# Four convolutions of the first group on one engine, with two images' attention among them

## The chip, the cores and the metric

One core of a Trainium2 chip runs the whole program. TensorE (PE) multiplies matrices; VectorE (DVE), ScalarE (ACT) and GpSimd (POOL) work on tiles of 128 partitions; SyncE (SP) issues the DMAs. The metric is the time of one execution on the device, in microseconds, lower is better.

## The reference, cut to what matters

Sixteen images of 3 x 256 x 256 are turned to gray, convolved with two 3x3 Scharr kernels, and the absolute values are added. With a class token in front this gives 257 tokens of 256 numbers for each image. One attention layer and one soft mixture of eight experts follow.

```python
gray = einsum('bchw,c->bhw', x, (0.2989, 0.587, 0.114))
edges = conv(gray, scharr, padding='SAME')            # two 3x3 kernels
edge = abs(edges).sum(axis=1) / 2
h = concatenate([cls_tok, edge], axis=1)              # 16 x 257 x 256
h = h + attention(layernorm(h), WQ, WK, WV)           # a score equal to 0, or above the diagonal, is masked
h = h + soft_moe(layernorm(h), slot_embeds, w1, b1, w2, b2)
```

## The kernel before, in words

The 16 images are worked in four groups of four (`G = 4`). A group goes through its attention, the dispatch to the slots (`disp_...`), the eight experts (`hidden`, `expert_out`) and the combination (`comb_...`). Convolution and first statistics of the next group are spread over the expert phase of the group before, on DVE. Only the first group has nothing to hide behind, and the change is about it.

There is no scheduler. Each engine's instructions stand in a list written by hand, and run in that order; semaphores (`wait_ge`, `then_inc`) tie the lists together. An instruction that waits holds back all behind it on its engine.

An image lies on 128 partitions, two rows (r = 0, 1) on each. Products in full precision are made of three matmuls of a high and a low part (`mm3`, lines 528 to 530); a high part is rounded by ACT (line 1011) and a low part taken by DVE (`lo`, line 1418).

The first stage, up to the attention, holds these things:

- Loads in SP's order: image 0 (`x_p`), `taps`, image 1 (`xrow`), the class token, `wq_n`, `wk_n`, `wv_n`, `sn_n` (the slot embeddings, 1 MB), `b1_n` and three rows of scales. Ten of them count up `const_loaded`, and PE (before line 559), ACT (before line 1039) and DVE (before line 1505) wait for all ten. SP then loads images 2 and 3, and shifts rows of `gray` by a partition with four DMAs an image (`load_halo`, lines 372 to 375).
- Setup: PE makes the product of the query and key weights (line 559) and transposes weights, slot embeddings and class token (line 533). ACT squares the slot embeddings (line 1039) and takes roots; DVE scales them (`sn_n`, line 1524). Then the class token's own attention and logits are worked out (`cf`, `hcls_b`, `yc`), since they are the same for all images. For these logits PE makes both 1024 columns on 128 partitions and, with 48 matmuls of two columns, their transposed form for `lclsT`.
- Images 0 and 2 are convolved on PE (`conv(s, k, r)`, line 547): for output k and row r nine matmuls whose stationary matrix is a shifted diagonal of one tap (`wmat`, 18 matrices, line 1509) add up in a PSUM bank. A matmul of fp32 data shows as two instructions. ACT takes absolute values, DVE adds both outputs (`pe_edge_sum`, line 1480) and makes statistics (`edge_stats`, lines 1485 to 1490).
- Images 1 and 3 are convolved on DVE (`conv_tap`, lines 1463 and 1465), nine taps for each of the two outputs, from `gray` with its halo.
- The calls of `conv` and of `conv_tap` are spread between the setup steps on their engines.

`attention_first`, in the lists of PE, ACT and DVE, comes next: for each image b normalised tokens (`attn_xhat`), their transposes (`attn_xT`, split by `attn_front`), `attn_g`, `attn_v`, `attn_scores`, the mask, the exp, `attn_pT` and `attn_out`. It begins only when all four images are ready. In its loop the front of image b + 2 and g and v of image b + 1 are made beside the scores of image b. Then the dispatch starts.

Of the kernel before, what the change touches and what calls it, by code (L numbers as in the profile page):

```python
# [5 lines left out]
def vit_tower(  # L6
# [56 lines left out]
    with ctx:  # L63
# [6 lines left out]
        def phase(*specs):  # L70

            with ExitStack() as s:
# [13 lines left out]
        taps = keep("taps", [P, 18])  # L86
        vcls_b = keep("vcls_b", [P, D])
# [14 lines left out]
        wide_id, wmat, gray_p, first_p, x_p, acc_s = phase(  # L102
            ("wide_id", [P, P + 2], f32), ("wmat", [P, 18, P + 2], f32), ("gray_p", [P, 2, R, XW], f32),
            ("first_p", [P, 2, R * D], f32), ("x_p", [P, CH, R * D], f32), ("acc_s", [P, 2, 2, R * D], f32))
# [43 lines left out]
        wq_n, wk_n, wv_n, sn_n, b1_n, sgam, gg, clsrow, junk, ssq, snorm, srin, cst, cmv, cve, csq, csc, \  # L148
            xc, xc_hi, xc_lo, gc_hi, gc_lo, cf, yc_hi, yc_lo, cmax, cnegm, csumc, cexpT = phase(
                ("wq_n", [P, C, D], f32), ("wk_n", [P, C, D], f32), ("wv_n", [P, C, D], f32),  # L150
                ("sn_n", [P, E, D], f32), ("b1_n", [E * J, P], f32), ("sgam", [P, C], f32),
                ("gg", [P, C], f32), ("clsrow", [P, D], f32), ("junk", [P, M], f32),
                ("ssq", [P, E], f32), ("snorm", [P, E], f32), ("srin", [P, E], f32),
                ("cst", [P, 2, 6], f32), ("cmv", [P, 2, 2], f32), ("cve", [P, 4], f32),
                ("csq", [P, 4], f32), ("csc", [P, 8], f32),
                ("xc", [P, D], f32), ("xc_hi", [P, C, P], f32r), ("xc_lo", [P, C, P], f32r),
                ("gc_hi", [P, C, P], f32r), ("gc_lo", [P, C, P], f32r), ("cf", [P, 4], f32),
                ("yc_hi", [P, C, P], f32r), ("yc_lo", [P, C, P], f32r), ("cmax", [P, 1], f32), ("cnegm", [P, 1], f32),
                ("csumc", [P, 1], f32), ("cexpT", [P, E], f32))
# [34 lines left out]
        def xT_bank(b, comb):  # L194
            if comb:
                return bank(1) if b == 1 else bank(0)
            return bank(0) if b % 2 == 0 else bank(7)

        def pT_bank(b, comb):
            if comb:  # L200
                return bank(0) if b < G - 1 else bank(3)
            return bank(5)
# [21 lines left out]
        acc_sbuf = [[acc_s[:, j, k, :].rearrange("p (r w) -> p r w", r=R) for k in range(2)] for j in range(2)]  # L224


        passed = sem("passed")
        const_loaded = sem("const_loaded")
# [11 lines left out]
        wmat_ready = sem("wmat_ready")  # L240
# [102 lines left out]
        def _(sp):  # L343
# [4 lines left out]
              .then_inc(const_loaded, 16)  # L348
# [100 lines left out]
        def _(pool):  # L449
# [3 lines left out]
            for s in (eo_summed, cls_stored, *out_stored):  # L453
                pool.sem_inc(s, 1)
# [1648 lines left out]
```

## Time and profile before

| | |
|---|---|
| median of 3 runs | 1402.39 us (1402.14 to 1403.23) |
| profiled execution | 1398.83 us |
| its span, first to last instruction | 1397.0 us |
| busy: PE, DVE, ACT, POOL | 94%, 69%, 59%, 28% of the span |
| granted PE clock, mean | 0.988 of full speed |
| DMA | 94.8 MB, mean 68 GB/s |

The span is cut into times from its first instruction. A timeline row gives start, busy time, engine, line, operation and the idle time before it with what ended it. The profiled execution is some 3.6 us shorter than the median.

### The profile page before, as it was taken

What the parts mean: (1) busy time and instruction counts of PE and PEld (TensorE: products, weight loads), DVE (VectorE), ACT (ScalarE), POOL (GpSimd) and SP (SyncE); (2) the same over time, 40 slices, a digit from 0 to 9 for tenths busy, and PEclk for the clock granted to TensorE, in tenths of its full rate; (3) what the DMA queues carried; (4) which work ended last, traced back from release to release, by engine and by line L of the source; (5) the groups of instructions that cost most, each with busy time, mean ns of one, the idle gap of its engine ahead of it and who ended that gap; (6) DMA issues with size and microseconds to landing.
All of it is one profiled execution on the core that took longest, in us unless ns stands there. A gap on an engine that the chain in (4) does not pass through costs nothing.

```text
span 1397.0 us, 24499 instructions
## 1 busy us (share of the span) xinstructions
PE 1311.6 (94%) x8149; PEld 1130.0 (81%) x8149; DVE 960.0 (69%) x1873; ACT 824.7 (59%) x1653; POOL 393.1 (28%) x315
## 2 busy tenths in 40 slices
PE   5877999999989999999989999999998999999998
PEld 4776678888889678888879767888888866888898
DVE  6767767777866876778777676787786676344443
ACT  3145876565545786556555677565554588555542
POOL 0002125444301214434401213454410212444420
PEclk9989999999999999999999999999999999999999
DMA  4000024343200014434200003443400001333310
GB/s 159 24 1 1 1 78 124 115 131 113 72 9 16 9 31 129 131 113 137 92 8 10 15 1 120 126 122 113 125 27 16 17 0 56 111 94 100 96 41 31
DMA packets 90385, 94.81 MB, mean 68 GB/s; under 512 B 6804, under 2 KB 82120, under 8 KB 90312
## 3 DMA queue, kind: packets, MB, share of 16 engines
q1 hardware_dynamic: 90312, 93.90, 21.9%
q8 instruction: 38, 0.62, 0.2%
q14 instruction: 35, 0.29, 0.1%
HBM read 86.03 MB, written 4.21 MB: 65 GB/s over the span
## 4 chain that ended last, share of the span: by engine, by line
PE 73%; DVE 15%; ACT 5%; issue 4%; DMA 1%; SPq 1%; POOL 0%; DVEq 0%; ACTq 0%; POOLq 0%
PE ps L528 21%; PE ps L530 20%; PE ps L529 20%; PE ps L757 5%; PE ps L533 5%; DVE ps L1465 2%; PE ps L547 2%; DVE cT_lo L1418 2%; DVE dT L1754 1%; DMA xrow<-in_x_dram 1%; ACT dT L1169 1%; DVE fin L1816 1%; DVE hres L1670 1%; DVE hT_lo L1418 1%; DVE w_hi L1778 0%
## 5 line engine op out<-in xcount | busy, mean ns | idle before, releaser
L528 PE MATMUL ps<-w_hi,hT_lo 128*128 128x256 f32 x1024 | 294.0, 287 | 9.3 <-DVE hT_lo L1418 6.0
L530 PE MATMUL ps<-w_hi,hT_hi 128*128 128x256 f32 x1024 | 289.6, 283 | 0.0
L529 PE MATMUL ps<-w_lo,hT_hi 128*128 128x256 f32 x1024 | 289.2, 282 | 0.0
L1198 ACT ACTIVATE ps<-ps,b1T 128x512 f32<-128x512 f32 x256 | 168.0, 656 | 115.7 <-PE ps L530 115.6
L481 POOL TENSOR_TENSOR w_lo<-w_in,w_hi 128x512 fp32r<-128x512 f32 x128 | 165.1, 1291 | 250.1 <-ACT w_hi L1011 250.1
L486 POOL TENSOR_TENSOR w_lo<-w_in,w_hi 128x512 fp32r<-128x512 f32 x128 | 165.7, 1295 | 239.8 <-DVE w_hi L1778 239.8
L1418 DVE TENSOR_TENSOR hT_lo<-ps,hT_hi 128x512 fp32r<-128x512 f32 x256 | 173.8, 687 | 80.9 <-ACT hT_hi L1011 71.9
L528 PEld LDWEIGHTS ps<-w_hi,hT_lo 128*128 128x128 f32 x1024 | 195.1, 191 | 34.7 <-DVE eo_f L1785 11.1
L528 PE MATMUL ps<-slot_hi,w_lo 128*128 (+3 forms) x536 | 209.8, 391 | 0.0
L530 PE MATMUL ps<-slot_hi,w_hi 128*128 (+3 forms) x536 | 207.1, 386 | 0.0
L529 PE MATMUL ps<-slot_lo,w_hi 128*128 (+3 forms) x536 | 206.1, 385 | 0.0
L529 PEld LDWEIGHTS ps<-w_lo,hT_hi 128*128 128x128 f32 x1024 | 195.3, 191 | 9.3
L530 PEld LDWEIGHTS ps<-w_hi,hT_hi 128*128 128x128 f32 x1024 | 195.4, 191 | 0.0
L1011 ACT ACTIVATE hT_hi<-ps 128x512 fp32r<-128x512 f32 x256 | 153.2, 598 | 8.1
L1465 DVE SCALAR_TENSOR_TENSOR ps<-gray,taps,ps 128x512 f32<-128x512 f32 x192 | 135.0, 748 | 0.0
L757 PE MATMUL ps<-d,yd 128*128 128x512 f32 x256 | 115.6, 594 | 5.0 <-issue 5.0
L530 PEld LDWEIGHTS ps<-slot_hi,w_hi 128*128 128x128 f32 x536 | 100.8, 188 | 21.0
L529 PEld LDWEIGHTS ps<-slot_lo,w_hi 128*128 128x128 f32 x536 | 101.8, 190 | 11.9 <-issue 1.0
L528 PEld LDWEIGHTS ps<-slot_hi,w_lo 128*128 128x128 f32 x536 | 101.8, 190 | 11.4 <-issue 1.0
L1778 DVE CAST w_hi<-w_in 128x512 fp32r<-128x512 f32 x128 | 77.0, 602 | 49.1 <-PE ps L530 35.8
L473 POOL TENSOR_TENSOR base<-base,edge 128x512 f32<-128x512 f32 x16 | 20.7, 1293 | 308.1 <-ACT base L1011 308.1
L1011 ACT ACTIVATE slot_hi<-eo_f 128x1024 f32 (+1 forms) x32 | 33.9, 1061 | 105.3 <-DVE eo_f L1785 105.3
(276 smaller groups left out, 2630.3 us busy)
## 6 DMA issues: line engine op xcount, KB each, us to landing
w_in<-in_L_ffn_w_dram SPq DMA_DIRECT2D x256, 256.0 KB, 2.7
xrow<-in_x_dram SPq DMA_DIRECT2D x14, 768.0 KB, 5.0
b_b<-in_L_ffn_b_dram SPq DMA_DIRECT2D x32, 128.0 KB, 3.0
out_dram<-fin SPq DMA_DIRECT2D x16, 256.0 KB, 2.0
gray<-gray SPq DMA_DIRECT2D x28, 112.0 KB, 2.3
x_p<-in_x_dram SPq DMA_DIRECT2D x2, 768.0 KB, 4.7
sn_n<-n_L_ffn_slot_embeds_dram SPq DMA_DIRECT2D x1, 1024.0 KB, 9.4
gray<-gray SPq DMA_DIRECT2D x28, 15.0 KB, 2.1
```

The source lines that it names most:

```text
L481: nc.gpsimd.tensor_tensor(w1_lo[:, q, :, :], w1_in[:, q % 2, :, :], w1_hi[:, q, :, :].bitcast(f32), ALU.subtract).then_inc(w1_split, 1)
L486: nc.gpsimd.tensor_tensor(w2_lo[:, q % 2, :, :], w2_in[:, q % 2, :, :], w2_hi[:, q % 2, :, :].bitcast(f32), ALU.subtract)\
L528: nc.tensor.matmul(o, w_lo, x_hi, start=first, stop=False, skip_group_check=shared)
L529: nc.tensor.matmul(o, w_hi, x_lo, start=False, stop=False, skip_group_check=shared)
L530: return nc.tensor.matmul(o, w_hi, x_hi, start=False, stop=last, skip_group_check=shared)
L533: return nc.tensor.transpose(o, i, ident[0:i.shape[0], 0:i.shape[0]])
L757: m = nc.tensor.matmul(bank(6 + c), yd[:, b % 2, r, c * P:(c + 1) * P], d[:, k, r, :], start=r == 0, stop=r == R - 1)
L1011: copy = lambda o, i, **k: nc.scalar.activation(o, i, ACT.Copy, **k)
L1198: nc.scalar.activation(bank(k), bank(k), ACT.Gelu, bias=b1T[:, bass.ds(e * J + j, 1)])\
L1418: return nc.vector.tensor_tensor(o, value, f(hi), ALU.subtract)
L1465: m = STT(acc, src, w, acc, ALU.mult, ALU.add)
L1778: nc.vector.tensor_copy(w2_hi[:, k, :, :], w2_in[:, k, :, :]).then_inc(w2_rounded, 1)
```

## The change

The edits fall in the stage before the first scores, and in the first turns of the first attention:

- All four images are convolved on PE. Of the nine taps of an output row, six belong to two input rows that lie on one partition, or on its neighbour and itself: the taps above and below that read the same row of the pair are added into one matrix. So an output row takes six matrices. They are `wmat[:, 0]` (same row), `wmat[:, 1]` (made by POOL) and `wmat[:, 2]` (made by DVE).
- `gray_p` holds four images; images 1 and 3 come through `xrow`, 0 and 2 through `x_p`. `conv_tap`, `gray_rest`, `edge_abs` and `load_halo` are no longer called for the first group.
- Taps and the three attention weights have semaphores of their own; the weights are loaded before image 1. PE's product and the matrices don't wait for the other six constants.
- ACT takes the absolute value of each output when that output is done, so `pe_conv_done` counts outputs.
- The two-column matmuls are gone: DVE multiplies the 1024-column logits with the identity and sums, to get `lclsT`.
- The class token's output, norm, logits and weights move into `attention_first`. On PE images 0's and 1's `attn_xT`, and image 0's `attn_g`, `attn_v`, stand among the convolutions of images 2 and 3. Two PSUM banks are swapped (5 and 7).
- In the first turn (b = 1) `attn_xT` and `attn_front` of image 2 come after `attn_pT` of image 0, and on DVE after image 1's mask.

The core of it, PE's list first:

```diff
             def conv(s, k, r):
-                for dy in range(3):
-                    shift, row = divmod(r + dy - 1, R)
-                    for dx in range(3):
-                        m = nc.tensor.matmul(acc_bank[k][:, r, :],
-                                             wmat[:, 9 * k + 3 * dy + dx, 1 + shift:1 + shift + P],
-                                             gray_p[:, s, row, dx:dx + D],
-                                             start=dy == dx == 0, stop=dy == dx == 2)
+                for dx in range(3):
+                    nc.tensor.matmul(acc_bank[k][:, r, :], wmat[:, 0, 3 * k + dx, :],
+                                     gray_p[:, s, r, dx:dx + D], start=dx == 0, stop=False)
+                for dx in range(3):
+                    m = nc.tensor.matmul(acc_bank[k][:, r, :], wmat[:, 1 + r, 3 * k + dx, :],
+                                         gray_p[:, s, 1 - r, dx:dx + D], start=False, stop=dx == 2)
...
                 attn_xT(0, 0, None)
                 attn_xT(0, 1, None)
+                conv(2, 1, 0)
+                conv(2, 1, 1)
+                class_tokens()
                 attn_g(0, 0, False)
+                conv(3, 0, 0)
+                conv(3, 0, 1)
+                class_logits()
                 attn_v(0, 0)
-                for b in range(G):
+                conv(3, 1, 0)
+                conv(3, 1, 1)
+                pe.wait_ge(act_setup, 13)
+                pe.wait_ge(dve_setup, 8)
+                attn_scores(0, 0)
+                attn_g(0, 1, False)
+                attn_v(0, 1)
+                for b in range(1, G):
                     attn_scores(0, b)
-                    if b >= 1:
-                        attn_pT(0, b - 1, False)
+                    if b == 1:
+                        pe.wait_ge(pe_edge_summed, G)
+                    attn_pT(0, b - 1, False)
+                    if b == 1:
+                        attn_xT(0, 2, None)
```

POOL's new part, and DVE's list in `attention_first`:

```diff
+            pool.wait_ge(taps_ready, 1)
+            nc.gpsimd.tensor_tensor(above[:, :, :], id_columns(0), tap_row(0), ALU.mult).then_inc(wmat_above, 1)
+            nc.gpsimd.tensor_tensor(wmat[:, 1, :, :], id_columns(1), tap_row(2), ALU.mult).then_inc(wmat_above, 1)
+            pool.wait_ge(wmat_above, 2)
+            nc.gpsimd.tensor_tensor(wmat[:, 1, :, :], wmat[:, 1, :, :], above[:, :, :], ALU.add)\
...
+                class_split()
                 attn_g(0, 0)
+                pe_edge_sum(2)
+                edge_stats(2, tokens)
+                class_logits()
                 attn_v(0, 0)
+                attn_mask(0, 0, attn)
+                pe_edge_sum(3)
+                edge_stats(3, tokens)
+                tokens_var(0, 1)
+                attn_g(0, 1)
+                attn_v(0, 1)
+                class_weights()
+                tokens_rstd(0, 1)
+                attn_xhat(0, 2, attn)
+                attn_xhat(0, 3, attn)
+                for b in range(1, G):
+                    attn_rinv(0, b - 1, attn)
+                    attn_pT(0, b - 1, False)
+                    attn_mask(0, b, attn)
+                    if b == 1:
+                        attn_front(0, 2, False)
```

ACT's list there:

```diff
                 attn_g(0, 0)
+                pe_edge_abs(3, 0)
+                class_weights()
                 attn_v(0, 0)
+                pe_edge_abs(3, 1)
+                act.wait_ge(gray_done, 2)
+                attn_g(0, 1)
+                root1(0, 1)
+                attn_exp(0, 0)
+                attn_v(0, 1)
```

## Rows read from the trace of the kernel before

**Rows 1.** The page, part 4: shares of the chain that ended last, by engine
```profile
PE 73%; DVE 15%; ACT 5%; issue 4%; DMA 1%; SPq 1%; POOL 0%; DVEq 0%; ACTq 0%; POOLq 0%
```

**Rows 2.** Timeline of the start: start us, busy us, engine, line, operation, idle before
```profile
8.83 0.63 ACT L1011 ACTIVATE acc_s<-xrow 128x512 f32<-128x512 f32 x1 [2.93 <-DMA xrow<-in_x_dram]
...
14.81 3.75 PE L559 MATMUL ps<-wk_n,wq_n 128*128 128x256 f32 x8 [14.81 <-DMA gam_b<-in_L_ffn_norm_gamma_dram]
...
15.26 2.60 DVE L1509 TENSOR_TENSOR wmat<-wide_id,taps 128x2340 f32<-128x2340 f32 x1
...
20.48 0.21 ACT L1043 ACTIVATE snorm<-ssq 128x8 f32<-128x8 f32 x1
...
21.81 2.19 DVE L1524 TENSOR_SCALAR sn_n<-sn_n,srin 128x256 f32<-128x256 f32 x8
...
24.05 1.97 PE L533 MATMUL ps<-ident,sn_n 128*128 128x128 f32 x16 [0.66 <-DVE sn_n L1524]
```

**Rows 3.** Timeline, PE: convolutions, one call (x18) or two (x36) each
```profile
25.86 4.05 PE L547 MATMUL ps<-gray_p,wmat 128*128 128x256 f32 x18
...
53.01 5.50 PE L547 MATMUL ps<-gray_p,wmat 128*128 128x256 f32 x18
...
66.63 9.48 PE L547 MATMUL ps<-gray_p,wmat 128*128 128x256 f32 x36
```

**Rows 4.** Groups by line, 0 to 83 us: count, busy us, mean ns, idle before
```profile
L1465 DVE SCALAR_TENSOR_TENSOR acc_s<-gray,taps,acc_s 128x512 f32<-128x512 f32 x32 | 22.6, 748 | 0.4
```

**Rows 5.** The page, part 6: a DMA's count, size and us from issue to landing
```profile
x_p<-in_x_dram SPq DMA_DIRECT2D x2, 768.0 KB, 4.7
```

**Rows 6.** The page, part 5: an op of POOL with two inputs
```profile
L481 POOL TENSOR_TENSOR w_lo<-w_in,w_hi 128x512 fp32r<-128x512 f32 x128 | 165.1, 1291 | 250.1 <-ACT w_hi L1011 250.1
```

**Rows 7.** Timeline, PE: first of the class token's 18 products, and the convolution behind them
```profile
35.40 0.47 PE L528 MATMUL ps<-wvT_hi,xc_lo 128*128 128x256 f32 x1
...
37.59 4.10 PE L547 MATMUL ps<-gray_p,wmat 128*128 128x256 f32 x18
```

**Rows 8.** Timeline, DVE: edge sum of image 0, and the first tap behind the class output
```profile
42.85 0.69 DVE L1480 TENSOR_TENSOR edge<-ps,edge 128x512 f32<-128x512 f32 x1 [2.55 <-ACT ps L1032]
...
46.87 3.64 DVE L1465 SCALAR_TENSOR_TENSOR acc_s<-gray,taps,acc_s 128x512 f32<-128x512 f32 x5
```

**Rows 9.** Timeline: class logits, first of 48 two-column matmuls, and the reduction behind
```profile
58.16 0.58 PE L528 MATMUL ps<-snT_hi,yc_lo 128*128 128x512 f32 x1
...
61.13 0.17 PE L528 MATMUL ps<-yc_hi,snT_lo 128*128 128x2 f32 x1
...
67.71 1.21 DVE L1586 TENSOR_REDUCE cmax<-ps 128x1 f32<-128x1024 f32 x1
```

**Rows 10.** Timeline, PE: scores of image 0, g of image 1, scores of image 3 begin
```profile
90.56 0.28 PE L528 MATMUL ps<-xT_hi,g_lo 128*128 128x258 f32 x1
...
92.00 0.28 PE L528 MATMUL ps<-xT_hi,qk_lo 128*128 128x256 f32 x1
...
110.48 0.28 PE L528 MATMUL ps<-xT_hi,g_lo 128*128 128x258 f32 x1
```

**Rows 11.** Timeline, DVE: the first mask begins, and the split of g behind it
```profile
92.64 0.69 DVE L1639 SCALAR_TENSOR_TENSOR masked<-ps,upper 128x516 f32<-128x516 f32 x1
...
94.89 0.68 DVE L1625 SCALAR_TENSOR_TENSOR g_lo<-ps,g_hi 128x512 fp32r<-128x512 f32 x1
```

**Rows 12.** Timeline, ACT: the table of exp, and the exp behind it
```profile
94.23 1.28 ACT L1107 ACT_TABLE_LOAD   x1
95.53 0.51 ACT L1107 ACTIVATE prob<-sm,negm 128x258 f32<-128x258 f32 x1
```

**Rows 13.** Windows: busy us of PE, PEld, DVE, ACT, POOL (counts), PE clock, DMA share, GB/s
```profile
48.00:49.00 1.00, 0.00 (x0) 0.00 (x0) 0.96 (x3) 0.00 (x0) 0.00 (x0) 1.00 0.00 0
...
51.00:52.00 1.00, 0.00 (x0) 0.00 (x0) 0.86 (x6) 0.00 (x0) 0.00 (x0) 1.00 0.00 0
...
53.00:54.00 1.00, 1.00 (x5) 0.82 (x4) 0.97 (x4) 0.73 (x2) 0.00 (x0) 0.50 0.00 0
```

More of the change, by code:

```diff
@@ L223, in vit_tower, with id_columns, tap_row @@
         acc_bank = [bank(k).rearrange("p (r w) -> p r w", r=R) for k in (6, 7)]
-        acc_sbuf = [[acc_s[:, j, k, :].rearrange("p (r w) -> p r w", r=R) for k in range(2)] for j in range(2)]
+        def id_columns(k):
+            return wide_id[:, k:k + P].rearrange("p (a n) -> p a n", a=1).to_broadcast([P, 6, P])
+        def tap_row(y):
+            return taps_y[:, y, :].rearrange("p (a b) -> p a b", b=1).to_broadcast([P, 6, P])
         passed = sem("passed")
+        taps_loaded = sem("taps_loaded")
+        attn_w_loaded = sem("attn_w_loaded")
         const_loaded = sem("const_loaded")
@@ L566, in _ @@
             conv(0, 0, 0)
+            conv(0, 0, 1)
             pe.wait_ge(dve_setup, 1)
@@ L572, in _ @@
             m.then_inc(pe_setup, 1)
-            conv(0, 0, 1)
+            conv(0, 1, 0)
+            conv(0, 1, 1)
             pe.wait_ge(dve_setup, 2)
@@ L579, in _ @@
             m.then_inc(pe_setup, 1)
-            conv(0, 1, 0)
+            conv(1, 0, 0)
+            conv(1, 0, 1)
             pe.wait_ge(dve_setup, 4)
@@ L590, in _ @@
             m.then_inc(pe_setup, 1)
-            conv(0, 1, 1)
+            conv(1, 1, 0)
+            conv(1, 1, 1)
             pe.wait_ge(dve_setup, 5)
@@ L1529, in _ @@
               .then_inc(dve_setup, 1)
-            for tap in range(0, 2):
-                conv_tap(0, tap, acc_sbuf[0], tokens)
             dve.wait_ge(act_setup, 4)
@@ L1546, in _ @@
             nc.vector.tensor_copy(xcls_lo[:, :, 0:1], xc_lo[:, :, 0:1]).then_inc(dve_setup, 1)
-            for tap in range(4, 6):
-                conv_tap(0, tap, acc_sbuf[0], tokens)
+            pe_edge_sum(0)
+            edge_stats(0, tokens)
+            pe_gray_rest(3, tokens)
             dve.wait_ge(act_setup, 10)
@@ L1605, in _, with class_weights @@
+            def class_weights():
+                dve.wait_ge(act_setup, 13)
+                nc.vector.reciprocal(rcls[:, :], csumc[:, :])
+                dve.wait_ge(act_setup, 15)
+                lo(ccls_lo[:, :, 0], cexpT[:, :], ccls_hi[:, :, 0]).then_inc(dve_setup, 1)
+                dve.wait_ge(dve_setup, 9)
+            SETUP_LINKS = link.n + 14
+            TOKEN_LINKS = tokens.n + 6
             A_LINKS = 25
```

369 lines of the change are left out of this document (187 added, 182 removed).

## The prediction

> **What bounds the kernel now.** I read the chain that ended last first: TensorE (PE) holds 73% of it, VectorE (DVE) 15%, ScalarE (ACT) 5% [rows 1]. Over the whole program the bound is PE, so a change that touches only the first stage must be read from the rows of that stage. There I read the timeline from the start. Until 14.8 us PE does nothing: its first matmul waits for ten loads at once, though the first two big ones had landed by 8.8 us [rows 2]. Then the setup and four image convolutions follow, two on PE (line 547) and two on DVE (line 1465, whose 32 instructions of 748 ns lie in this stage [rows 4]), until the attention's first scores at 90.56 us; its last scores start at 110.48 us [rows 10]. The stage ends on a hand-to-hand chain of PE, DVE and ACT, not on one full engine. What counts is when the last scores start: behind them both kernels run the same instructions in the same order.
>
> **The convolutions.** One call of conv(s, k, r) is 18 instructions in 4.05 us at full clock [rows 3]. The last one's own duration overlaps, so the pitch is about 0.214 us (an estimate: 17 pitches and one 0.4 us tail make 4.05). Six matrices in place of nine make 12 instructions, 2.57 us, and a pair of calls (both rows of one output) 5.15 us, with 0.2 us more until a reader sees it. Eight pairs are 41.2 us of PE against 8 calls x 3.86 = 30.9 us now: PE gets 10.3 us more. DVE loses all its taps of this stage, 22.6 us busy in line 1465 [rows 4] beside four first taps, and the halo transfers in front of them. Against that PE loses the two-column products of the class token: they run from 61.13 us to the next convolution at 66.63 us, 5.5 us [rows 3, 9]. DVE takes over their result from the 1024-column logits with two more passes.
>
> **The start.** Both the matrices and the queries' product now wait on loads of their own. The three attention weights take the place of the second image, and are as many bytes as it; the second image was read at 8.83 us [rows 2], so PE starts at about 8.8. Its product took 3.75 us from 14.81 [rows 2], with four transposes some 4.4 in all, and will again: 13.2 us. Matrices: DVE made 2340 columns in 2.60 us [rows 2], so 768 take 0.9; POOL's two-input op takes 1.29 us for 512 columns [rows 6], so 768 take 1.9 and its three in a row 5.8. From the taps at about 7 us (at worst as late as 11) they are there at 13.8 (at worst 18). The first pair then ends at 19.0 (at worst 23.2). Both are ahead of what comes next: the transposes of the slot embeddings need sn_n scaled. For this all constants must be in (14.8, unchanged), ACT's squares and the root end at 20.7 as now, and DVE's scaling takes 2.19 us from its start [rows 2]. Now DVE begins it at 21.81 because it is busy; then at 21.2. Transposes start at 23.4, against 24.05. So the earlier start of PE is worth nothing by itself: it only pays for the first pair, which is done in a hole. Any delay of the matrices, POOL's included, is hidden up to 4.4 us by this wait, and costs its full length beyond.
>
> **PE's own path to the first scores.** From 23.4: transposes 1.8 to 25.2 [rows 2, 3]. Pair (0,1) to 30.35, three transposes 0.6 to 30.95, pair (1,0) to 36.1, the class products 2.2 (35.40 to 37.59 now [rows 7]) to 38.3, pair (1,1) to 43.4, six more products, 0.9 (estimate from the same rows), to 44.3, pair (2,0) to 49.5. The DVE chain beside it: pair (1,1) read 43.6, abs 0.6, then edge sum, statistics and class output, which took 42.85 to 46.87 [rows 8] = 4.0, with three small steps 0.6, then xhat 0.7: 49.6. This is a tie with PE, not a wait. Eight transposes 1.3 to 50.9, pair (2,1) to 56.1, class transposes 0.5, attn_g 1.44 (twelve matmuls, 90.56 to 92.00 [rows 10]) to 58.0, pair (3,0) to 63.2, class logits 2.97 (58.16 to 61.13 [rows 9]) to 66.1, attn_v 1.44 to 67.6, pair (3,1) to 72.7. DVE's class work behind the logits: four passes, of which the reduction is 1.21 [rows 9], about 4.1 us, to 70.2, and ACT's exp 1.2 more to 71.4: in time. So scores of image 0 start at 72.7 against 90.56: 17.9 us earlier.
>
> **What is given back.** In the new order DVE's queue holds much between image 0's and image 1's scores. Mask from 74.2, 2.25 us (92.64 to 94.89 [rows 11]) to 76.5; edge sum and statistics of image 3, 2.1, and the variance to 78.75; g split 0.68 [rows 11] to 79.4. ACT, in order: root of the second half 79.1, exp table, 1.28 [rows 12], to 80.4, exp 1.0 to 81.4, copy of v to 81.9; only then DVE splits v (82.6), copies class weights, rstd, xhat of two images (84.4), rinv, pT (85.3), mask of image 1 (87.6), xT of image 2 (88.2). PE's g(0,2) waits for that: 88.3, then out 89.7, v 91.2, xT, scores of image 2 at 93.2, pT 94.6, g(0,3), out, v, and scores of image 3 at 99.5. Now they are at 110.48 [rows 10]: 11.0 us earlier. So of 17.9 us some 6.9 are given back in this join, because g(0,2) stands behind image 1's mask, and two table switches lie inside. Every queue passed: SP's two image loads go out at about 10 and 14 us with no halo loads between them, and nothing waits for them before 20 us; POOL's three new ops end long before its next work, the base of image 0 (about 86 us).
>
> The nearest row on the **table switch**: the exp table took 1.28 us from 94.23 and the exp itself starts at 95.53 [rows 12], so nothing is added behind it. The Trainium skill (ScalarE: Activation LUTs, What ACT_TABLE_LOAD costs) puts a drain of about 1.38 us beside each load; this trace disagrees, and the sum goes by the row. By the page the exp switch would put 1.4 us more on the join, 9.6 instead of 11.0 before the clock's term.
>
> **The clock.** In the hole from 19.0 to 23.4 us PE idles 4.4 us. Now it idles from before 48 to past 52 us at granted 1.00, and afterwards runs at 0.50, that is 1.2 GHz [rows 13]; the convolution there took 5.50 instead of 4.05 us, 1.45 more, and the next one lost as much (9.48 for two, against 8.1) [rows 3]. I take one such loss, 1.5 us; bounds are 0 and two of them, 3. In the join PE waits anyway, so a half clock there costs little. **Sum:** 11.0 - 1.5 = 9.5 us. The profiled execution of now took 1398.83 us (span 1397.0); it would be 1389.3. The median of the runs shown is 3.6 us above it, at 1402.39; carried to it: 1392.9. Past the last scores nothing is gained or lost by the edits: the expert phase is PE-bound with its loads ahead.
>
> **Rivals.** (a) *No half clock after the hole*, which is a little shorter than the one that brought it now, and the clock loss of now has no successor: 11.0 us, or more by 1.5 if the dispatch phase too escapes one: 1391.4 to 1389.9. (b) *The table switch drains* as in the page's rule: exp of image 0 1.4 us later, and the DVE queue behind it: 1394.3. Against it speaks the 1.30 us from load to exp [rows 12]. (c) *The constants come later*, because the third image's 768 KB are now issued at 10 us into the same queue, where they were alone before. Such a transfer takes 4.7 us from issue [rows 5]; half of it on sn_n is likely at most, since it stands behind: 2.4 us, 1395.3, at the worst 4.7, 1397.6. For it: PE has no slack against sn_n, every us there is a us of the end. (d) *The handovers slip*: at 49.6 and 72.7 PE, DVE and ACT arrive together by my sum; each is in-order, and half a microsecond late at each of six handovers, plus a class chain that ends behind pair (3,1), give 3 to 6 us: 1396 to 1399, with the upper part inside 0.2%. (e) *Slower*: the fp32 convolutions now follow one another from 23 to 73 us, and if the clock stays at 1.2 GHz there, work w takes 2w. Break-even is 11.0 us of full-speed work, two pairs; 13.8 us make it slower by 0.2%. With three pairs at half clock, 15.5 us, 1406.9. Against it: PE pauses nowhere over 1 us in that stretch, and 25.86 shows full speed after a short pause [rows 3]. That the change does not do what it says is ruled out by the code: DVE has no taps left in this stage.
>
> **Chances.** Forecast 0.48, (a) 0.14, (b) 0.07, (c) 0.10, (d) 0.16, (e) 0.05. About 0.2% (2.8 us) is what a measurement of this kernel can tell from no change. Of (c) 0.03 and of (d) 0.06 end inside it. Faster: 0.48 + 0.14 + 0.07 + 0.07 + 0.10 = 0.86; same 0.09; slower 0.05. The range goes from (a)'s end with the clock's gain, 1389.5, to 1399.5, which leaves out (e), the top of (c) and (d), and a little below.
>
> **What would show it.** First PE matmul near 8.8; slot transposes near 23.4 with a PE hole in front; line-547 calls of 12 instructions at 0.214 us; first xhat as pair (2,0) ends, near 50; scores of image 0 near 73 to 75, of image 3 near 100 to 101; a hole of some 9 us in all between 77 and 93. Wrong would be: constants landing past 15.5, a PE at half clock over more than 4 us between 25 and 72, or a gap at the end of the first stage that doesn't reach the end of the run.

## The result, and the profile after

| | before | changed |
|---|---|---|
| median | 1402.27 us (1401.91 to 1403.23, 4 runs) | 1392.73 us (1389.6 to 1393.92, 4 runs) |
| profiled execution, span | 1398.83, 1397.0 us | 1393.92, 1392.1 us |
| mean granted PE clock of it | 0.988 | 0.984 |

The ratio is 0.9929, with a 95% interval of 0.9912 to 0.9945: faster by 0.7%, 9.5 us of the median. The two profiled executions differ by 4.9 us only; the section on the reasons comes back to that.

The page of the changed kernel, part 4, the chain that ended last by engine, is the one of before [rows 1] to the per cent:

```profile
PE 73%; DVE 15%; ACT 5%; issue 4%; DMA 1%; SPq 1%; POOL 0%; DVEq 0%; ACTq 0%; POOLq 0%
```

So, as before, the page doesn't show the change; the timeline of the first stage does. PE of the changed kernel, start us, busy us, engine, line, operation, idle before:

```profile
8.64 3.78 PE L585 MATMUL ps<-wk_n,wq_n 128*128 128x256 f32 x8 [8.64 <-DMA wv_n<-in_L_attn_WV_dram]
...
13.75 1.59 PE L572 MATMUL ps<-gray_p,wmat 128*128 128x256 f32 x6 [0.48 <-POOL wmat L485]
...
23.66 3.29 PE L553 MATMUL ps<-ident,sn_n 128*128 128x128 f32 x16 [4.43 <-DVE sn_n L1593]
...
51.64 1.30 PE L553 MATMUL ps<-ident,xhat 128*128 128x128 f32 x8 [0.31 <-DVE xhat L1679]
...
73.99 0.47 PE L548 MATMUL ps<-xT_hi,g_lo 128*128 128x258 f32 x1
...
81.15 0.39 PE L548 MATMUL ps<-xT_hi,g_lo 128*128 128x258 f32 x1 [2.50 <-DVE g_lo L1691]
...
85.53 1.12 PE L553 MATMUL ps<-ident,xhat 128*128 128x128 f32 x4 [1.15 <-DVE xhat L1679]
...
89.90 0.58 PE L548 MATMUL ps<-xT_hi,qk_lo 128*128 128x256 f32 x1 [3.25 <-DVE xT_lo L1477]
...
97.23 0.37 PE L548 MATMUL ps<-xT_hi,g_lo 128*128 128x258 f32 x1
...
103.71 0.31 PE L548 MATMUL ps<-xT_hi,g_lo 128*128 128x258 f32 x1
```

The rows of L548 with g_lo are the scores of images 0, 1, 2 and 3; that of 89.90 is the g of image 2. PE starts 6.2 us earlier than before, works off the first pair of convolutions, and stands 4.43 us for the slot embeddings (23.66; before 24.05 [rows 2]). Scores of image 0 begin at 73.99 in place of 90.56, 16.6 us earlier; those of image 3 at 103.71 in place of 110.48 [rows 10], 6.8 us earlier. From the first to the last scores it takes 29.7 us where it took 19.9. This stretch, the join, is where PE changes from convolutions to attention; it gives back 9.8 us.

What PE waits for there is on ACT and DVE. ACT of the changed kernel:

```profile
77.93 1.28 ACT L1273 ACT_TABLE_LOAD   x1
80.54 0.21 ACT L1273 ACTIVATE sd<-ve 128x4 f32<-128x4 f32 x1 [1.33 <-DVE ve L1895]
80.76 1.28 ACT L1143 ACT_TABLE_LOAD   x1
82.06 0.51 ACT L1143 ACTIVATE prob<-sm,negm 128x258 f32<-128x258 f32 x1
```

and DVE:

```profile
83.67 0.69 DVE L1477 TENSOR_TENSOR v_lo<-ps,v_hi 128x512 fp32r<-128x512 f32 x1 [2.57 <-ACT v_hi L1052]
...
86.31 0.68 DVE L1477 TENSOR_TENSOR pT_lo<-ps,pT_hi 128x512 fp32r<-128x512 f32 x1
86.91 0.69 DVE L1705 SCALAR_TENSOR_TENSOR masked<-ps,upper 128x516 f32<-128x516 f32 x1
...
89.16 0.69 DVE L1477 TENSOR_TENSOR xT_lo<-ps,xT_hi 128x512 fp32r<-128x512 f32 x1
```

The root's table is loaded at 77.93, its input comes at 80.5, the exp's table follows: exp of image 0 starts at 82.06, though its mask was ready at 78.2. DVE then makes image 1's mask from 86.91, and only behind it, at 89.16, the split of image 2's transposes for which PE has waited 3.25 us.

### The profile page after: what moved, and what is told of

Its sections match the earlier page's. It is cut to its first block, busy times and chain, and to the rows that moved or that the text cites. A ratio compares the mean times of both kernels' runs of the same rounds, so it can differ in the third digit from the quotient of the medians.

```text
span 1392.1 us, 24467 instructions
## 1 busy us (share of the span) xinstructions
PE 1319.1 (95%) x8149; PEld 1137.9 (82%) x8149; DVE 943.8 (68%) x1847; ACT 824.9 (59%) x1653; POOL 399.2 (29%) x318
## 4 chain that ended last, share of the span: by engine, by line
PE 73%; DVE 15%; ACT 5%; issue 4%; DMA 1%; SPq 1%; POOL 0%; DVEq 0%; ACTq 0%; POOLq 0%
PE ps L548 21%; PE ps L550 20%; PE ps L549 20%; PE ps L783 5%; PE ps L553 5%; DVE ps L1528 2%; DVE cT_lo L1477 2%; PE ps L572 1%; PE ps L575 1%; DVE dT L1820 1%; ACT dT L1205 1%; DVE fin L1882 1%; DMA xrow<-in_x_dram 1%; DVE hres L1736 1%; DVE eo_f L1851 1%
## 5 line engine op out<-in xcount | busy, mean ns | idle before, releaser
L548 PE MATMUL ps<-w_hi,hT_lo 128*128 128x256 f32 x1024 | 293.8, 287 | 8.1 <-DVE hT_lo L1477 4.1
L548 PEld LDWEIGHTS ps<-w_hi,hT_lo 128*128 128x128 f32 x1024 | 195.1, 191 | 33.3 <-DVE eo_f L1851 11.7
L548 PE MATMUL ps<-slot_hi,w_lo 128*128 (+3 forms) x536 | 209.8, 391 | 0.0
L548 PEld LDWEIGHTS ps<-slot_hi,w_lo 128*128 128x128 f32 x536 | 101.8, 190 | 11.4 <-issue 1.0
```

What stands on the lines that cost most here:

```text
L548: nc.tensor.matmul(o, w_lo, x_hi, start=first, stop=False, skip_group_check=shared)
```

## The experiments

Kernels 1 to 4 ran on one chip, 5 to 8 on another, 9 to 12 on a third; each group has its own runs of the kernel before, and ratios are against those. "First scores" and "last scores" are the starts of image 0's and image 3's scores in the profiled execution.

| kernel | median us | ratio (95%) | first scores | last scores |
|---|---|---|---|---|
| 1 changed again | 1391.06 | 0.9933 (0.9915 to 0.9952) | 73.98 | 103.47 |
| 2 sequential | 1391.58 | 0.9938 (0.9915 to 0.9961) | 83.43 | 103.37 |
| 3 nine per row | 1406.89 | 1.0042 (1.0023 to 1.0062) | 89.92 | 119.08 |
| 4 exp before root | 1390.46 | 0.9928 (0.9910 to 0.9947) | 74.70 | 101.91 |
| 5 xT before mask | 1387.82 | 0.9892 (0.9872 to 0.9911) | 74.02 | 100.42 |
| 6 join filled | 1390.15 | 0.9907 (0.9890 to 0.9924) | 75.28 | 102.39 |
| 7 hole filled | 1389.66 | 0.9905 (0.9887 to 0.9923) | 72.39 | 101.21 |
| 8 late start | 1390.48 | 0.9915 (0.9897 to 0.9932) | 73.32 | 102.71 |
| 9 two orders | 1386.52 | 0.9896 (0.9871 to 0.9921) | 75.22 | 97.75 |
| 10 two orders, hole filled | 1383.57 | 0.9873 (0.9848 to 0.9898) | 72.50 | 96.56 |
| 11 both filled | 1383.44 | 0.9872 (0.9847 to 0.9896) | 72.40 | 94.93 |
| 12 POOL after DVE | 1391.17 | 0.9922 (0.9896 to 0.9948) | 74.93 | 104.10 |

### 1: the changed kernel again

No edit. 

> The changed kernel, unaltered, timed again beside the kernel before. My theory: the scores of image 3 start 6.8 us earlier (103.71 against 110.48) in every execution, and what the total gains beyond or below this is where the half-clock stretches of PE happen to fall. So single executions scatter over some 4 us along with the mean granted clock (1389.6 at 0.990, 1393.9 at 0.984 so far), the stage's own gain stays near 7 us, and the median is 1391 to 1394. Rival: the scatter has nothing to do with the clock; then executions of equal mean clock differ as much as those of different clock.

1391.06 us (1389.47 to 1392.73, 6 runs) against 1401.7 (1396.71 to 1404.1, 14 runs). The trace repeats itself: 73.98 and 103.47. What varies is the rest of the run, with the mean granted clock. Of the 14 runs of before the fastest has 1396.71 us at 0.988, the slowest 1404.10 us at 0.981. At 0.988 stand 1396.71 and 1398.91 us of before and 1391.13 of the changed kernel, at 0.985 stand 1399.02 and 1392.73: some 6 to 8 us apart at the same clock, and the last scores moved by 6.8 to 7.0. Executions of about the same clock are up to 2.2 us apart here (1396.71 and 1398.91), against 7.4 between the ends of the scatter, so the rival is out.

The profiled execution of kernel 1 has the same mean clock as that of before, 0.988, and so can be compared with it row by row. The issue of the fourth group's class rows (SP's queue):

```profile
1104.86 0.47 SPq L448 DMA_DIRECT2D out_dram<-fcls  x1
```

Before it is at 1112.19, 7.3 us later, and the spans are 1389.3 and 1397.0 us, 7.7 apart: what is won at the last scores reaches the end. The other 3 us of the medians go with the clock. An estimate from all runs on record of both kernels (34 of before on the three chips of the experiments, mean clock 0.9838; 10 of the changed kernel, 0.9869), by a straight line of time against mean clock with one slope: 7.1 us apart at equal clock, and 0.97 us for each 0.001 of clock, so 3.0 us for the difference of 0.0031. That is a relation between runs; no kernel here changed the clock outside the first stage by an edit.

### 2: the interleaving undone

PE's list (those of ACT and DVE alike):

```diff
-                attn_xT(0, 0, None)
-                attn_xT(0, 1, None)
                 conv(2, 1, 0)
                 conv(2, 1, 1)
                 class_tokens()
-                attn_g(0, 0, False)
                 conv(3, 0, 0)
                 conv(3, 0, 1)
                 class_logits()
-                attn_v(0, 0)
                 conv(3, 1, 0)
                 conv(3, 1, 1)
+                attn_xT(0, 0, None)
+                attn_xT(0, 1, None)
+                attn_g(0, 0, False)
+                attn_v(0, 0)
```

behind which the loop over the images is that of before. 

> One part undone: the four convolutions stay on PE with six matrices, but no attention stands among them. Images 0 and 1 are transposed only when all four images are ready, and the first attention's loop has the order of the kernel before, as have ACT's and DVE's lists. Theory A (the gain is the convolutions' cost, and the placing of attention among them is given back in the join): the last convolution ends 4 us earlier (near 70), tokens are ready near 74.6, the scores of image 0 start near 81, those of image 3 near 101, 2 to 3 us before the changed kernel's 103.71; total 1389 to 1392. Theory B (the placing is what pays): the scores of image 3 start near 108 to 110, total 1397 to 1401.

First scores at 83.43, 9.4 us later (the theory said 81); last scores at 103.37, the same as in the changed kernel, where the theory said 101. The median of 1391.58 us is as theory A had it. PE of this kernel:

```profile
75.91 1.97 PE L553 MATMUL ps<-ident,xhat 128*128 128x128 f32 x8 [6.02 <-DVE xhat L1671]
...
83.43 0.28 PE L548 MATMUL ps<-xT_hi,g_lo 128*128 128x258 f32 x1
...
103.37 0.28 PE L548 MATMUL ps<-xT_hi,g_lo 128*128 128x258 f32 x1
```

It has a hole of 6.02 us ahead of the transposes, and then goes from first to last scores in 19.94 us, as the kernel before does (19.92). So placing two images' attention among the convolutions brought 9.4 us, and the join took all of it back: with the orders of the join as they stand, this half of the change is worth nothing. All that the change gains comes from the rest: the convolutions, with the two-column products of the class token left out (5.5 us in the prediction's sum; no kernel tests them by themselves).

### 3: nine matmuls a row again

```diff
             def conv(s, k, r):
+                for dx in range(3):
+                    nc.tensor.matmul(acc_bank[k][:, r, :], wmat[:, 0, 3 * k + dx, :],
+                                     gray_p[:, s, r, dx:dx + D], start=dx == 0, stop=dx == 2)
```

The three added products are overwritten by the six that follow. 

> Nine matmuls for each output row in place of six: three more are issued ahead of the six and overwritten by them, so the output is the same and only PE's work grows. 16 calls times 6 instructions times 0.214 us are 20.6 us more PE. Two of the calls lie in the hole before the slot embeddings' transposes, 14 on PE's path: 18 us. Theory: PE's path is the bound from 23 to 74 us, so the scores of image 0 start near 92 and the total is 1409 to 1412, slower than the kernel before by 0.5%; without the folding, four convolutions on PE do not pay. Rival (PE waits for DVE and ACT there anyway): under 10 us more, total below 1403.

First scores at 89.92, 15.9 us later than in kernel 1 (six instructions take 1.30 us from the start of one group to the start of the next, so 16 calls are 20.7 us more; the hole hides the first pair's two, 2.6, and 1.6 come back because the half clock behind it is gone, as kernel 7 shows: 16.5). The hole is 1.44 us and the transposes behind it take 1.97 us at full clock. Last scores are at 119.08, 8.6 us later than before, and the kernel is slower than before, 1.0042. Against kernel 1 it is 15.6 us at the last scores and 15.8 in the median: what is lost in this stage reaches the end of the run, as near as the medians tell. The theory's 92 and 1409 to 1412 us were both too high (89.92 and 1406.89), for the most part because it left out the half clock that goes away; the rival's "under 10 us" is out. All four images on PE with nine matrices are a loss; six matrices in place of nine make the change pay.

### 4: exp ahead of the second root

```diff
-                root1(0, 1)
                 attn_exp(0, 0)
                 attn_v(0, 1)
+                root1(0, 1)
```

> One order on ACT: in the join the exp of image 0 and the copy of v of image 1 come ahead of the root of the second half's variances, which wait for DVE's statistics of image 3. The exp table is still in place then, so one table load of 1.28 us leaves the chain to the split of v. Theory (the join is bound by DVE's queue standing behind the copy of v at 83.67): the exp starts near 78.2 in place of 82.06, DVE's split of v near 81.1, and all behind it 2.5 us earlier; scores of image 3 near 101.2, total 2 to 3 us below the changed kernel run beside it. Rival (the join is bound elsewhere, by PE at half clock or by the root): within 0.5 us of it.

ACT of this kernel:

```profile
78.94 0.51 ACT L1143 ACTIVATE prob<-sm,negm 128x258 f32<-128x258 f32 x1 [0.31 <-DVE negm L1712]
...
80.53 1.28 ACT L1273 ACT_TABLE_LOAD   x1
```

Exp starts 3.1 us earlier and one table load is out of its way. From first to last scores it takes 27.2 us in place of 29.5: 2.3 us. Counted from the first scores, PE's g of image 2 begins 1.4 us sooner than in the changed kernel (14.47 against 15.91 us); most of the rest fits the clock, which is back at 1.00 from 93 us and not from 96. In the total only 0.6 us of it show, with 0.7 lost at the start, and the intervals overlap, so the total (2 to 3 us by the theory) doesn't settle it.

### 5: image 2's transposes ahead of image 1's mask

```diff
                     attn_pT(0, b - 1, False)
-                    attn_mask(0, b, attn)
                     if b == 1:
                         attn_front(0, 2, False)
+                    attn_mask(0, b, attn)
```

That is DVE's list; in ACT's, `attn_cls(0, b - 1)`, the class term of image 0, goes behind `attn_front(0, 2, False)` in the same way.

> One order in the first turn of the attention: DVE splits image 2's transposed tokens ahead of image 1's mask, and ACT copies them ahead of the class term of image 0. Theory (PE's g of image 2 stands behind the mask, at 89.90 us while its transposes ended at 86.65): it starts near 88.1, and the scores of image 3 1.5 to 2 us before 103.7; total 1 to 2 us below the changed kernel's 1391.1 at equal mean clock. Rival (mask first or split first is a mere exchange, since the exp of image 1 then comes later and the next pT waits): scores of image 3 within 0.5 us of 103.7.

DVE and PE of this kernel:

```profile
86.94 0.68 DVE L1477 TENSOR_TENSOR xT_lo<-ps,xT_hi 128x512 fp32r<-128x512 f32 x1
```

```profile
87.68 0.39 PE L548 MATMUL ps<-xT_hi,qk_lo 128*128 128x256 f32 x1 [1.46 <-DVE xT_lo L1477]
...
100.42 0.31 PE L548 MATMUL ps<-xT_hi,g_lo 128*128 128x258 f32 x1
```

PE's g of image 2 begins 2.2 us earlier; the last scores 3.1 to 3.3 us, since the clock too comes back sooner (it is at 1.00 from 92 us, in the changed kernel only behind 95). The median is 1.8 to 2.7 us below those of the three kernels with the old order on this chip; their intervals overlap a little (0.9892 against 0.9905 to 0.9915), so the total leans the same way rather than proves it. The mask, 2.2 us of DVE that PE did not need yet, stood in front of a split that PE waited for.

### 6: matmuls in the waits of the join

```diff
                 attn_v(0, 1)
+                pe.wait_ge(pe_abs_done, 2 * G - 1)
+                fill(20)
                 ...
+                        fill(8)
                         attn_xT(0, 2, None)
+                        fill(28)
```

`...` marks lines left out, the definition of `fill` among them: n matmuls of 256 columns into a bank that nothing else uses by then; nothing reads them. The added wait makes sure of the bank. 

> PE is kept at work in the join by products nobody reads, in a bank that is free: 20 behind v of image 1, 8 and 28 around the transposes of image 2, at 0.117 us each, so as long as the waits there. Nothing else changes. Theory (the half clock from 82 to 96 us costs, since g, out and v of 2.6 us each lie in it at twice their full-clock time): the granted clock stays 1.00 up to 97 us, scores of image 3 start 2 to 2.5 us earlier, near 101.4, total 2 us lower. Rival (as my prediction had it, PE waits in the join anyway and the clock there costs next to nothing): scores of image 3 within 0.7 us of 103.7, while the clock is 1.00.

Windows of the changed kernel in the join (busy us of PE, PEld, DVE, ACT, POOL with counts, PE clock, DMA share, GB/s):

```profile
80.00:84.00 4.00, 2.85 (x16) 2.60 (x16) 1.36 (x6) 3.06 (x7) 0.00 (x0) 0.77 0.00 0
84.00:88.00 4.00, 1.50 (x6) 0.72 (x4) 3.86 (x13) 1.98 (x4) 0.49 (x1) 0.50 0.02 4
88.00:92.00 4.00, 2.10 (x10) 2.10 (x11) 1.78 (x4) 0.00 (x0) 0.77 (x1) 0.50 0.00 0
92.00:96.00 4.00, 4.00 (x21) 4.00 (x21) 1.19 (x3) 1.57 (x5) 0.00 (x0) 0.53 0.00 0
```

and of kernel 6:

```profile
82.00:86.00 4.00, 3.43 (x27) 3.02 (x26) 1.40 (x5) 3.50 (x8) 0.00 (x0) 1.00 0.00 0
86.00:90.00 4.00, 3.34 (x29) 3.18 (x28) 3.86 (x10) 1.39 (x3) 1.19 (x1) 1.00 0.00 0
90.00:94.00 4.00, 3.65 (x30) 3.44 (x30) 1.53 (x4) 1.07 (x4) 0.10 (x1) 1.00 0.00 0
```

PE of kernel 6, g of image 2 and the last scores:

```profile
91.19 0.38 PE L548 MATMUL ps<-xT_hi,qk_lo 128*128 128x256 f32 x1 [0.35 <-DVE xT_lo L1486]
...
102.39 0.31 PE L548 MATMUL ps<-xT_hi,g_lo 128*128 128x258 f32 x1
```

In the changed kernel PE is at 1.2 GHz (0.50) from 82 to past 95 us, and the 21 instructions of 92 to 96 fill the window: there it isn't waiting, it is slow. Filled, the clock stays at 1.00, and the join takes 27.1 us in place of 29.5 to 29.7: the half clock of the join costs 2.4 to 2.6 us. All of that lies behind g of image 2: from the first scores to it, it is 15.91 us in both kernels (73.99 to 89.90, 75.28 to 91.19), and from it to the last scores 13.81 against 11.20. So while PE still waited, the half clock cost nothing; it costs from the moment the waits are over. The first scores came 1.3 us later here, since the first half-clock stretch lasted to 29.6 us in this execution in place of 27.5. The totals of kernels 6, 7 and 8 (0.9907, 0.9905, 0.9915) are not told apart from the changed kernel's 0.9933, their intervals overlap with its own.

### 7: matmuls in the hole ahead of the slot transposes

```diff
             conv(0, 0, 0)
+            for again in range(3):
+                for dx in range(3):
+                    nc.tensor.matmul(acc_bank[0][:, 1, :], wmat[:, 0, dx, :],
+                                     gray_p[:, 0, 1, dx:dx + D], start=dx == 0, stop=dx == 2)
             conv(0, 0, 1)
```

The nine products are overwritten by the call behind them. 

> Nine matmuls of the second convolution call are issued three sets more, ahead of it, and overwritten: 18 instructions, 3.86 us of PE in the hole of 4.4 us before the slot embeddings' transposes. Theory: the stretch at 1.2 GHz from about 24 to 27.5 us goes away; the 16 transposes end after 1.97 us in place of 3.29 and the next six convolution instructions after 1.46 in place of 1.85; all PE's path, and the scores of image 0, 1.5 to 1.7 us earlier than 73.99, near 72.4. Rival: the transposes are late by DVE's scaling, and the clock makes no difference to what follows; scores of image 0 within 0.4 us.

```profile
23.74 1.97 PE L553 MATMUL ps<-ident,sn_n 128*128 128x128 f32 x16 [0.32 <-DVE sn_n L1597]
...
72.39 0.47 PE L548 MATMUL ps<-xT_hi,g_lo 128*128 128x258 f32 x1
```

With the hole down to 0.32 us the transposes take 1.97 us, not 3.29 to 3.67, and the first scores come at 72.39: the half clock behind the hole costs 1.6 us. The last scores come 2.3 to 2.5 us earlier, since the join takes 28.8 us here in place of 29.5 to 29.7.

### 8: PE starts as late as before

```diff
             pe.wait_ge(attn_w_loaded, 16 * 3)
+            pe.wait_ge(const_loaded, 16 * 6)
```

> One part undone: PE's first product waits for all constants again, as in the kernel before, so PE starts near 14.9 in place of 8.6 us. Theory (the early start only fills a hole): product and transposes to 19.3, pair (0,0) to 24.5, behind the slot embeddings that are ready at 23.65: 0.9 us lost, and 1.5 us won because there is no hole and no half clock at 24 us. Scores of image 0 at 73.4 to 74.9, total within 1 us of the changed kernel. Rival (the early start is what gains in this stage, some 6 us): scores of image 0 near 80, total 1397.

PE starts at 15.4 us. The slot transposes begin at 24.72, 1 us later, but at full clock, and the first scores come at 73.32, 0.7 us earlier than with the early start. The early start of PE is worth nothing: what PE does early it only waits for later. The order of the loads stays as changed in this kernel, so that part is not tested by itself.

### 9, 10, 11: both orders, and both fillings

Kernel 9 has the edits of 4 and 5, kernel 10 that of 7 as well, kernel 11 also `fill(20)` and `fill(10)` at the first and the last place of kernel 6.

> Both orders of the join at once: image 2's transposes and their split ahead of image 1's mask, and image 0's exp ahead of the second root. Alone, the first brought the last scores to 100.42, the second from 103.7 to 101.9 while image 0's scores began 0.7 us later. Theory (the two shorten different links of the same hand-to-hand chain, table loads and mask): the gains add, scores of image 0 near 74.3 and of image 3 near 98.5, some 2 us less than with the first order alone, so a total near 1386. Rival (PE's own work and its half clock bound the join once one wait is gone): scores of image 3 stay at 100 to 100.5 and the total near 1388.

> As the kernel with both orders, with 9 repeated matmuls (overwritten later, nothing uses them) in PE's hole before the slot transposes. Theory: the clock stays at 1.00 there, the transposes take 1.97 instead of 3.29 us, and all behind is 1.6 us earlier: scores of image 0 near 72.7, of image 3 near 97, total near 1384.5. Rival: DVE's chain, not PE, sets the pace behind 50 us, then image 0's scores come 1.6 earlier but image 3's by under 0.5.

> As the one before, with 20 and 10 more matmuls into an unused bank in the two waits of the join. Alone in the changed kernel such filling kept the clock at 1.00 through 78 to 96 and cut 2.6 us from image 0's to image 3's scores. Theory: with both orders PE's half clock is still what stretches g, out and v of the join, so 1 to 2 us are left to gain: scores of image 3 near 95.5, total near 1383. Rival: with the waits shortened by the two orders the filling stands in the way of real work as much as the clock gives back: 97 again, total unchanged within 1 us.

PE of kernel 9:

```profile
86.55 0.39 PE L548 MATMUL ps<-xT_hi,qk_lo 128*128 128x256 f32 x1 [1.57 <-DVE xT_lo L1477]
...
97.75 0.30 PE L548 MATMUL ps<-xT_hi,g_lo 128*128 128x258 f32 x1
```

The join takes 22.5 us in place of 29.7, 7.2 less: more than the 3.1 and 2.3 of the two orders alone; the clock stayed at 1.00 through the join, without filling. Kernel 10 gets the first scores at 72.50 (2.7 us earlier) but a half-clock stretch of some 3.3 us from just before 80 (window 80 to 84: 0.59), so that the join takes 24.1 us and the last scores are only 1.2 us earlier. Kernel 11 fills that too: its join takes 22.5 us again, and the last scores are at 94.93, 15.6 us ahead of the kernel before. So with both orders the half clock of the join is worth 1.5 us, and the shortened waits alone do not keep it away (they did in kernel 9, not in kernel 10). At the last scores the gains of the orders add, as the theory had it. The total of kernel 9, 1386.52 us, is near the theory's 1386, but its ratio is no better than kernel 5's (0.9896, 0.9892), so what the second order adds there isn't shown. With the second filling the last scores went as the theory said, and the total as the rival: 11 is 0.13 us below 10, since of the 1.6 us at the last scores 0.7 are left where the dispatch begins (123.60 against 124.31 us), and that the scatter hides. At 1383.4 to 1383.6 us both beat the kernel before, and by their ratios the changed kernel too (0.9873 and 0.9872, at most 0.9898, against 0.9933, at least 0.9915), though it didn't run beside them.

### 12: POOL's matrix behind DVE's

```diff
             pool.wait_ge(taps_ready, 1)
+            pool.wait_ge(wmat_below, 7)
             nc.gpsimd.tensor_tensor(above[:, :, :], id_columns(0), tap_row(0), ALU.mult).then_inc(wmat_above, 1)
```

> The changed kernel with one more wait: POOL begins its three matrix operations only when DVE has made its own seven. Theory (DVE's operations with two inputs run slower while POOL works): DVE's gray sums go back to about 0.68 from 1.96 us and the matrix of the rows below, six columns blocks at once, to about 0.96 from 2.56. POOL's matrix is then ready near 18 instead of 13.7, the first pair of convolutions ends near 23 instead of 19.2, still ahead of the scaled slot embeddings at 23.6, and PE's hole nearly closes, so the transposes run at full clock: scores of image 0 near 72.4, total 1 to 2 us below the changed kernel. Rival (POOL has nothing to do with it, for instance PE or a DMA does): DVE's operations stay at 1.8 to 2.6 us, POOL's matrix comes past 20, the first pair passes 25 and all behind is 1.5 to 2 us later than in the changed kernel.

DVE of the changed kernel, and POOL beside it:

```profile
7.23 0.96 DVE L1575 TENSOR_TENSOR wmat<-wide_id,taps_y 128x768 f32<-128x768 f32 x1
8.11 1.96 DVE L1499 SCALAR_TENSOR_TENSOR first_p<-x_p,first_p 128x512 f32<-128x512 f32 x1
10.10 1.84 DVE L1501 SCALAR_TENSOR_TENSOR gray_p<-x_p,first_p 128x512 f32<-128x512 f32 x1
11.86 2.56 DVE L1578 TENSOR_TENSOR wmat<-wide_id,taps_y 128x768 f32<-128x768 f32 x1
```

```profile
7.28 2.23 POOL L482 TENSOR_TENSOR above<-wide_id,taps_y 128x768 f32<-128x768 f32 x1 [3.75 <-DVE taps_y L1571]
9.48 1.91 POOL L483 TENSOR_TENSOR wmat<-wide_id,taps_y 128x768 f32<-128x768 f32 x1
11.47 2.13 POOL L485 TENSOR_TENSOR wmat<-wmat,above 128x768 f32<-128x768 f32 x1
```

and DVE, then POOL, of kernel 12:

```profile
8.57 0.68 DVE L1500 SCALAR_TENSOR_TENSOR first_p<-x_p,first_p 128x512 f32<-128x512 f32 x1
9.29 0.69 DVE L1502 SCALAR_TENSOR_TENSOR gray_p<-x_p,first_p 128x512 f32<-128x512 f32 x1
9.90 0.95 DVE L1579 TENSOR_TENSOR wmat<-wide_id,taps_y 128x768 f32<-128x768 f32 x1
...
13.19 1.84 DVE L1502 SCALAR_TENSOR_TENSOR gray_p<-xrow,first_p 128x512 f32<-128x512 f32 x1
```

```profile
12.71 1.77 POOL L483 TENSOR_TENSOR above<-wide_id,taps_y 128x768 f32<-128x768 f32 x1 [9.18 <-DVE wmat L1582]
```

The same three instructions take 0.68, 0.69 and 0.95 us when POOL is idle, and the one that now falls beside POOL's work takes 1.84. Read by their ends, the three of the changed kernel finish at 10.07, 11.94 and 14.42 us, which is 0.56, 0.55 and 0.82 behind the ends of POOL's three (9.51, 11.39, 13.60): each seems to stand until the operation of POOL that it met is over, and then to take about its own time. The late one of kernel 12 fits too: 15.03, 0.55 behind 14.48. POOL stands for DVE in the same way: its first two operations end 1.32 us behind the end of DVE's operation that was running when each began (8.19 to 9.51, 10.07 to 11.39; in kernel 12 13.15 to 14.48 and 15.03 to 16.35), and so they do to 0.01 us in the traces of all twelve kernels. The two engines take turns. The Trainium skill (SBUF — State Buffer, Who interferes with whom) has the rule: a DVE instruction with two SBUF inputs contends with a GpSimd instruction that reads SBUF, the port pair that they share is an exclusive lock, and the order of issue decides who is blocked. The trace agrees, on both sides.

The rest of the expectation missed. The hole didn't close, it moved to 13.8 us, ahead of the first pair (4.64 us for `wmat` from POOL); the pair then ran at half clock, 2.90 us for the first six instructions in place of 1.59:

```profile
18.39 2.90 PE L573 MATMUL ps<-gray_p,wmat 128*128 128x256 f32 x6 [4.64 <-POOL wmat L486]
...
26.33 1.91 PE L554 MATMUL ps<-ident,sn_n 128*128 128x128 f32 x16
```

It ended past 26, not at 23, the 4.4 us of waiting that had covered such delays were used up, and the first scores came at 74.93, 1 us later than in the changed kernel.

## Why the prediction came out as it did

**Start and hole: as worked out.** First matmul 8.64 (8.8), matrices 13.75 (13.8), slot transposes 23.66 (23.4), hole 4.43 us (4.4). That the early start is worth nothing by itself is shown by kernel 8. Inside it, DVE's part was mis-sized: its gray sums and its matrix took 6.4 us where 2.3 would do without POOL. The wait in the hole hid it. The rule on the page of the Trainium skill named above applied here, and the sum had not used it.

**PE's path to the first scores: right to 0.3 us.** The sum without the clock's term gave 72.7; kernel 7, at full clock, gives 72.39. With the half clock it is 73.99. Six instructions in 1.30 us, start to start, are 0.216 each (0.214). The tie at 49.6 held: PE waited 0.31 us for xhat, everything being 1.3 us late with the clock.

**The join: right but for the clock.** The sum gave 26.8 us from first to last scores; at full clock it takes 27.1 (kernel 6). The order of steps and their starts agree: exp 82.06 (80.4, of the 1.7 between them 1.3 from the first stretch), the transposes' split at 89.16 (88.2). The *drain* of rival (b) isn't there: the load of 80.76 takes 1.28 us and exp starts at 82.06, 0.02 us behind its end, and the load itself begins 0.01 us behind the end of the root (80.54 and 0.21). The Trainium skill (ScalarE: Activation LUTs, What ACT_TABLE_LOAD costs) puts about 1.38 us of drain beside each load; the trace of the changed kernel again doesn't show it.

**The step that failed:** "In the join PE waits anyway, so a half clock there costs little." It costs 2.4 to 2.6 us (kernel 6), because the stretch outlasted the waits: image 2's g, image 0's output and the first quarter of image 2's v stood on the critical path at 1.2 GHz from 89.9 to 95.8 us. Up to 89.9 the sentence holds, and behind it fails. With 1.6 us for the first stretch (1.5 taken), the clock takes 4.0 to 4.2 us, not 1.5: 99.5 and that are 103.5 to 103.7, and measured are 103.47 (kernel 1) and 103.71. At the last scores the gain was 6.8 us, where the prediction had 9.5. The hole between 77 and 93 us, "some 9 us in all", was 6.9 (2.50, 1.15 and 3.25), as PE was slower at what lay between.

**The total** came out at 9.5 us nevertheless, and that was luck: some 3 us of clock outside the stage, which the sum put at nothing, stood in for the 2.7 us that it had too much at the last scores. Behind the last scores both kernels run the same instructions, and the profiled pair keeps 4.9 to 6.9 us of lead. The issue of the second and the fourth group's class rows (SP's queue), first the kernel before, then the changed one:

```profile
460.10 0.29 SPq L438 DMA_DIRECT2D out_dram<-fcls  x1
...
1112.19 0.28 SPq L438 DMA_DIRECT2D out_dram<-fcls  x1
```

```profile
453.23 0.29 SPq L448 DMA_DIRECT2D out_dram<-fcls  x1
...
1107.48 0.45 SPq L448 DMA_DIRECT2D out_dram<-fcls  x1
```

6.9 us ahead, then 4.7, and 4.9 at the end: the changed kernel's profiled execution had the lower clock (0.984 against 0.988), and is 1.2 us above its median, where that of before is 3.6 below. What it loses between the two rows fits the clock: in windows of 10 us it has two half-clock stretches about 700 to 730 us (0.84, 0.86) and two at 1030 to 1060 (0.83, 0.83), the kernel before one each (0.83 at 730 to 740; 0.97 and 0.86 at 1050 to 1070). Carrying the difference over to the median by adding 3.6 us took for granted that both stand alike to theirs. The prediction named a gap at the end of the stage that doesn't reach the end of the run as a sign of being wrong; this pair shows it (6.8 and 4.9), kernel 1's profiled execution at equal clock does not (7.0 and 7.7). Over more runs (kernel 1) some 7 us are the first stage's and some 3 go with the clock. Why most executions of the kernel before have the lower mean clock is open; no experiment was made on it.

**Rivals.** (a), no half clock, didn't occur. (b), the table's drain, isn't in the trace, as said. (c), later constants: the slot embeddings were scaled 0.3 us later than summed, no more. (d), slipping handovers: not seen, the 0.31 us ahead of 51.64 is the only wait that the timeline shows on PE from 26 to 73 us. (e), half clock over the convolutions: from 28 to 80 us the clock is 1.00.

**What the prediction didn't ask** is what each half of the change is worth. Six matrices in place of nine: 15.9 us at the first scores, 15.6 at the last (kernel 3). The placing: 9.4 us at the first and nothing at the last (kernel 2).

## What to carry to other kernels

Work that is moved forward gains only what reaches the next point where all engines meet; measure there, and look in each engine's list for work that nobody waits for (a mask, a root with its table) in front of work that somebody does. Two such swaps brought some 6 us at the last scores here. Price a half-clock stretch by what stands on the critical path from the end of the waits until the clock is back: in the join (kernel 6) that was all of its cost.

## What was not expected of the hardware

- DVE's operations with two inputs in SBUF stand while one of POOL's runs: 1.96, 1.84 and 2.56 us in place of 0.68, 0.69 and 0.95, each ending 0.55 to 0.82 us behind POOL's (changed kernel and kernel 12). POOL's stand for DVE's too, and end 1.32 us behind them. Even an operation on two columns is held: 0.86 us beside POOL in kernel 12, 0.15 in the changed kernel.
- How long PE stays at half clock behind the same hole differs from one execution to the next: the slot transposes took 2.49 (kernel 2), 3.29, 3.53 and 3.67 us in kernels of the same start, and the full clock came back at 27.5 us (changed kernel) or at 29.6 (kernel 6), whose first scores are 1.3 us later.
- The time of a whole run goes with its mean granted clock: 7.4 us between 0.988 and 0.981 for one and the same kernel, though runs of equal clock can be 3.6 us apart (kernel 2, 1393.04 and 1396.65 us, both at 0.985). Ten microseconds of gain need several runs of both kernels, and a look at their clocks.
